# Repeated writes of the score tiles in the softmax attention of a two-layer transformer kernel

### What does this kernel compute?

```python
# per layer and sample, q, k, v: 16 heads x 512 tokens x 8
logits = jnp.einsum('bhsd,bhtd->bhst', q, k) / math.sqrt(8)
att = jax.nn.softmax(logits, axis=-1)
out = jnp.einsum('bhst,bhtd->bhsd', att, v)

# in the windowed attention of layer 1
def l2norm(t):
    return t / jnp.clip(jnp.linalg.norm(t, axis=-1, keepdims=True), 1e-12)
```

### What does the change do?

Each score tile for exponentials is written three times into its bank, in the last two groups of a stage four times. The 32 tiles for maxima that come ahead of a stage are written four times. The reader is signalled after the last write. The weights and the moving data of all writes of a tile are the same, and each write replaces the one before. In the windowed attention, a clamp of the squared norms (`tensor_scalar` max) becomes a `tensor_reduce` by maximum over pairs of which one half is a constant.

```diff
+ISSUES = (3, 3, 3, 3)
+ISSUES_LAST = (4, 4, 4, 4)
+ISSUES_AHEAD = 4
...
+        sq2 = sb("sq2", [128, 2, LH, 2])
...
+                step(nc.vector.memset(sq2[:, :, :, :], 1e-24))
...
                         elif kind == "a":
...
-                            r = mm(o[:, :], *score_operands(n, s), start=True, stop=True)
+                            for _ in range(ISSUES_AHEAD):
+                                r = mm(o[:, :], *score_operands(n, s), start=True, stop=True)
...
                         def score_for_max(n, s):
...
-                            mm(bank[i % 3][:, :], *score_operands(n, s), start=True, stop=True).then_inc(a_mm, 1)
+                            for _ in range(ISSUES_AHEAD if l == 0 and n < 2 else 1):
+                                r = mm(bank[i % 3][:, :], *score_operands(n, s), start=True, stop=True)
+                            r.then_inc(a_mm, 1)
...
                         def score_minus_max(n, t, k):
...
-                            mm(bank[(3, 4, 6)[v % 3]][:, :], kst[rows_k, n, pair, t * 128:(t + 1) * 128],
-                               qst[rows_k, n, pair, :], start=True, stop=True).then_inc(s_mm, 1)
+                            for _ in range((ISSUES if n + 2 < NU else ISSUES_LAST)[k]):
+                                r = mm(bank[(3, 4, 6)[v % 3]][:, :], kst[rows_k, n, pair, t * 128:(t + 1) * 128],
+                                       qst[rows_k, n, pair, :], start=True, stop=True)
+                            r.then_inc(s_mm, 1)
...
-                            link(nc.vector.tensor_reduce(a, by_head(sqr[m % 2]), axis=AX.X, op=ALU.add))
-                            ts(a, a, 1e-24, None, ALU.max).then_inc(f_ss, 1)
+                            link(nc.vector.tensor_reduce(sq2[:, m % 2, :, 0], by_head(sqr[m % 2]), axis=AX.X, op=ALU.add))
+                            nc.vector.tensor_reduce(a, sq2[:, m % 2, :, :], axis=AX.X, op=ALU.max).then_inc(f_ss, 1)
```

### What did one profiled run look like?

The page is one execution under the profiler, slowest core; times in us unless marked ns, Lnnn a source line. Parts: engine busy times, 40 slices in busy tenths (PEclk is TensorE's granted clock), DMA queues, the critical chain, the costliest instruction groups (busy, mean ns, idle before and its releaser), DMA issues. The chain is left out here.

```text
span 3094.5 us, 40220 instructions
## 1 busy us (share of the span) xinstructions
PE 2470.3 (80%) x13102; PEld 1186.1 (38%) x13102; DVE 1722.4 (56%) x3824; ACT 1704.2 (55%) x3827; POOL 546.3 (18%) x699
## 2 busy tenths in 40 slices
PE   2789877878689987777878897878787898787777
PEld 1227412535323732253532462235452255224444
DVE  1754574656383466456547346564746735657473
ACT  0464365766355435666726543576663643577574
POOL 0112102121021211313001121130301122012120
PEclk9789677898887967889878896799997879799898
DMA  5201210000110121000011021000002012100000
GB/s 198 64 26 46 56 42 1 1 1 4 54 42 21 46 56 42 1 1 1 5 54 42 23 72 48 23 1 1 1 8 67 26 50 72 32 12 1 1 1 31
DMA packets 95302, 98.43 MB, mean 32 GB/s; under 512 B 12864, under 2 KB 79680, under 8 KB 94656
## 3 DMA queue, kind: packets, MB, share of 16 engines
q1 hardware_dynamic: 90992, 87.32, 9.5%
q0 software_dynamic: 4096, 8.40, 1.0%
HBM read 52.03 MB, written 42.86 MB: 31 GB/s over the span
## 5 line engine op out<-in xcount | busy, mean ns | idle before, releaser
L1240 ACT ACTIVATE stage_memory<-banks 128x512 f32<-128x512 f32 x1024 | 543.5, 598 | 344.7 <-PE banks L874 341.8
L1577 DVE TENSOR_REDUCE mx<-banks 128x1 f32<-128x512 f32 x896 | 561.0, 684 | 195.1 <-PE banks L861 193.8
L890 PE MATMUL banks<-stage_memory 128*16 128x512 f32 x2048 | 334.4, 732 | 81.6 <-ACT stage_memory L1256 81.2
L874 PE MATMUL banks<-stage_memory 51*128 51x512 bf16 x1024 | 366.8, 452 | 33.0 <-ACT stage_memory L1240 33.0
L861 PE MATMUL banks<-stage_memory 48*128 48x512 bf16 x896 | 343.1, 467 | 47.8 <-DMA stage_memory<-scr_parts 25.2
L1343 ACT ACTIVATE stage_memory<-banks,lm,nrm 128x192 f32<-128x192 f32 (+1 forms) x512 | 249.1, 513 | 0.2
L1743 POOL TENSOR_TENSOR rs<-ve,mhalf 128x4 f32<-128x4 f32 x49 | 49.7, 1016 | 1029.1 <-DVE ve L1416 1027.0
L1769 POOL TENSOR_TENSOR stage_memory<-stage_memory,tab 128x512 f32<-128x512 f32 x128 | 162.7, 1272 | 352.7 <-ACT stage_memory L1301 332.4
L1687 DVE TENSOR_REDUCE lm<-banks 128x4 f32<-128x768 f32 (+1 forms) x128 | 112.5, 879 | 147.9 <-PE banks L1070 147.6
L861 PEld LDWEIGHTS banks<-stage_memory 48*128 48x128 bf16 x896 | 64.7, 98 | 322.7 <-DVE mx L1577 173.9
L1611 DVE TENSOR_TENSOR stage_memory<-stage_memory,banks 128x352 f32<-128x352 f32 (+1 forms) x144 | 78.9, 548 | 160.8 <-PE banks L953 62.0
(11 more groups left out here) (227 smaller groups left out, 4763.3 us busy)
## 6 DMA issues: line engine op xcount, KB each, us to landing
stage_memory<-scr_parts SPq DMA_DIRECT2D x256, 96.0 KB, 2.6
scr_parts<-stage_memory SPq DMA_DIRECT2D x34, 384.0 KB, 2.6
scr_parts<-stage_memory SPq DMA_DIRECT2D x34, 256.0 KB, 2.9
stage_memory<-scr_x SPq DMA_DIRECT2D x24, 256.0 KB, 3.3
mw<-in_moe_w SPq DMA_DIRECT2D x1, 4900.0 KB, 21.4
scr_parts<-stage_memory SPq DMA_DIRECT2D x34, 128.0 KB, 2.8
scr_y<-stage_memory SPq DMA_DIRECT2D x8, 448.0 KB, 3.0
fw<-in_ffn_w SPq DMA_DIRECT2D x1, 3114.0 KB, 27.8
```

The lines of the kernel that those rows point to most:

```text
L874: mm(bank[(3, 4, 6)[v % 3]][:, :], kst[rows_k, n, pair, t * 128:(t + 1) * 128], qst[rows_k, n, pair, :], start=True, stop=True).then_inc(s ...
L890: r = mm(bank[5][32 * hh:32 * hh + 16, :], vaug[u][:, t, GRP * g + hh, :], pt[(v + k) % PTB], start=(t == 0), stop=(t == NT - 1))
L1240: fn(pt[v % PTB], bank[(3, 4, 6)[v % 3]][:, :], ACT.Exp, scale=float(DH) ** -0.5) \
L1577: nc.vector.tensor_reduce(mx[n % 2][:, c:c + 1], bank[i % 3][:, :], axis=AX.X, op=ALU.max).then_inc(a_mx, 1)
```

### How fast was the old version?

| what | value |
|---|---|
| time, median of 3 (range) | 3062.68 us (3058.15 to 3077.71) |
| profiled execution, its own time / its span | 3096.2 us / 3094.5 us |
| mean granted TensorE clock | 0.848 |
| PE busy | 2470.3 us (80%), 13102 matmuls |
| DVE busy / ACT busy | 1722.4 us (56%) / 1704.2 us (55%) |
| scores for exponentials, PE L874 | x1024, 366.8 us busy |
| scores for maxima, PE L861 / L785 | x896, 343.1 us / x128, 69.7 us |
| weighing the values, PE L890 | x2048, 334.4 us busy |
| exponentials, ACT L1240 | x1024, 598 ns each |
| maxima, DVE L1577 | x896, 684 ns each |

### Faster or slower?

The changed kernel takes 3816 us (median of 4, 3750 to 3838) against 3061 us. Two of its four executions (3833 and 3838 us) were slow ones, so the ratio goes by the other two, 3750 and 3799 us, and by the kernel before run beside them: 1.23 times as long (95% interval 1.222 to 1.239). 3140 us was forecast, at most 3230.

A forecast was written before the change was run, and what follows sets the result against it. VectorE was taken to bound attention at clock 1.00, TensorE at lower clock and with repeats; eight stages add about 95 us, tiles ahead about 10, stage edges give back 25: 3140 us from 3061, range 3020 to 3230.

The forecast's parts named there:

- about 105 us for both: Attention stages and tiles for maxima ahead: eight stages add about 95 us, the tiles ahead about 10 us.
- TensorE is the slowest engine where the clock is low, VectorE where it is 1.00: Attention stages: at clock 1.00 a tile takes 0.77 us, near VectorE's 684 ns for maxima; at lower clock TensorE is slowest.
- A TensorE that never idles keeps the clock at 1.00: Attention stages: the change removes no work; its possible gain is a never idle TensorE that holds the clock at 1.00.
- The repeats queue in their half, 0.21 us each at full clock, and a tile for maxima hides beside them: Score tiles: repeats stay in one half of the rows and queue, about 0.2 us per write; the maxima tile runs alongside.
- A stage takes 138 us with all writes at full clock, against 126 before, both as averages of the two layers: Each of eight attention stages: 87 us, 36 us and some 15 us of steps make about 138 us against 126.
- the term of 15 us for the steps of neighbouring stages between the tiles: Within a stage: some 15 us of steps in between the tiles, which nothing hides any more.
- The first six groups cost 87 us and a share of the steps: First six groups: a quad takes 3.6 us, 0.91 us per tile against VectorE's 0.77, so 96 tiles take 87 us.
- The tiles ahead add 10 us: Tiles for maxima ahead: four writes of 0.21 us against 0.68 us on VectorE add about 10 us.
- Slow stretches at the edges give back 25 us: Edges of the attention stages: fewer slow stretches give back 25 us.
- The exchanged clamp is a few microseconds at most: Windowed attention: exchanging the clamp of the squared norms changes the time by a few microseconds at most.

### Why the prediction missed

A stage is one layer's attention for two samples: 32 tiles for maxima ahead of it, six groups in which maxima and exponentials alternate, and two groups with exponentials alone. The kernel has eight stages.

**The main cause.** The repeats added TensorE time, three or four writes of a score tile instead of one, and did not bring the clock that was to pay for it. A score tile has 51 contraction rows and lies in one half of the array's rows; its repeats queue there, one after another, while the other half stays empty. In the changed kernel TensorE was busy 68.6 of 71 us in the last two groups of the first stage at a granted clock of 0.50, and each write took 0.43 us. With a second, unused matmul beside each write in the other half, there and in the tiles for maxima ahead, the same number of score writes ran at 1.00, 0.21 us each, in 42 us. By the profiled executions the change made 3095 us into 3797, and the added matmuls made that 3422. So 375 of the 703 us lost went away with the higher clock, 355 of them in the stages. The other 328 us stayed at a mean clock of 0.92. They are the longer stream: the stages with what comes ahead of them took 346 us more than before the change, where the forecast had about 105 us for both.

The steps of the prediction, in their order:

- *TensorE is the slowest engine where the clock is low, VectorE where it is 1.00.* Before the change VectorE was ahead at 1.00, but narrowly: busy 17.0 of 20 us, TensorE 16.2. With the repeats TensorE was the slowest at either clock: at 1.00 busy 18.7 of 20 us, VectorE 14.2. ScalarE's wait for scores grew from 342 to 863 us.
- *A TensorE that never idles keeps the clock at 1.00.* This is the step that failed. TensorE was busy 97% of the stretch and had the lower clock. The Trainium skill says in "TensorE: Matmul & The Clock Gate", section "What's actually happening", that activity releases the throttle and that the clock is set by how busy TensorE has been; read as busy time in a profile, that rule gives the forecast made here, and the trace disagrees: 97% busy at 0.50. With single writes and a matmul beside each in the other half, the last two groups of the second stage had 81% busy time (19.5 of 24 us) and a clock of 0.93.
- *The repeats queue in their half, 0.21 us each at full clock, and a tile for maxima hides beside them.* Right: 0.21 us at 1.00, 0.43 us at 0.50. The Trainium skill says in the same page, section "Part 3: Packing small matmuls", that matmuls in different parts of the array run concurrently, and the trace agrees: pairs start within 0.01 us of each other.
- *A stage takes 138 us with all writes at full clock, against 126 before, both as averages of the two layers.* Too small, even where its condition held. With the other half filled the first stage ran at 1.00 throughout and took 103 and 42 us, 145 us together, where the kernel before took 113: 32 us more, not 12. A quad, four tiles and the weighing of their values, was not the reason: one of the first six groups took 3.25 us instead of the forecast 3.6 at 1.00, one of the last two 3.9 instead of 4.5. What was too small is the term of 15 us for the steps of neighbouring stages between the tiles: 24 x 3.25 + 8 x 3.9 = 109 us leave an estimated 36 of the 145, if all quads are like these two. In layer 1 the first six groups alone took 124 to 142 us at a clock of 0.76 to 0.89.
- *The first six groups cost 87 us and a share of the steps.* In the changed kernel they took 130 us on average (1038 us in eight stages), against 95 before. With only these groups repeated the kernel took 3367 us against 3079: 288 us for 1536 added writes. At a clock of 1.00 the first stage's took 103 us against 85 before at 0.91, so even the best clock leaves them a loss.
- *The tiles ahead add 10 us.* They added 167 us at a clock of 0.54, and with the other half filled, at 0.94, still 70 us. The sum was too small by its own terms: four writes of 0.21 us are 0.16 us longer than the 0.68 us of the reduction, which is 41 us for 256 tiles; and at the lower clock the four writes are 1.7 us.
- *Slow stretches at the edges give back 25 us.* They gave nothing: the tiles ahead and the last two groups, where these stretches lie, became longer, and everything outside the attention stages took 1775 us after and 1774 us before.
- *The exchanged clamp is a few microseconds at most.* Not isolated. Everything outside the attention stages together moved by 1 us in the changed kernel, and was 8 to 20 us shorter in the four other kernels with this clamp (partners added, last two groups written once, only the first six groups repeated, partners without repeats).

Not settled: whether the clock follows the filled rows, the number of matmuls under way or the weight loads, since the added matmul changed all of them at once. A narrower partner in the other half was not tried. A partner is not enough everywhere either: in the tiles ahead, written once and with a partner each, the clock was 0.58 on the mean against 0.52 before. In the first six groups, where a tile for maxima lies in the other half beside every third write, the clock was 0.74 on the mean at 94% busy time in one stretch of 20 us; that the empty half is the cause there too is argued from the last two groups, not shown, since no bank was free for a partner.

### What carries over to other kernels?

TensorE's busy share does not say what clock it will get: look at the granted clock beside the rows that a matmul covers, in the very stretch. Repeating a matmul that covers half of the rows adds its whole time with each repeat and can leave the clock down; if anything is issued for the clock's sake, try it in the idle half, where the pairs here ran side by side. One unused matmul beside each tile of the last two groups and of the tiles ahead, together with the exchanged clamp, gave 0.7% (which of the two gave how much is open), where the repeats cost 23%. And price such a change with the lower clock as a case of its own, above all if its benefit is the clock itself.

### What did the runs show of the hardware?

The clamp's `tensor_scalar` on 128x8 elements took 170 to 1266 ns before, 530 ns on the mean, the `tensor_reduce` that replaces it 169 to 172 ns. The line before and the line after (duration ns min/median/max):

```profile
L1652 DVE TENSOR_SCALAR nrm<-nrm x128: 170/172/1266, 515.1 to 2970.3; 128x8 f32<-128x8 f32 x128
```

```profile
L1662 DVE TENSOR_REDUCE nrm<-sq x128: 169/170/172, 703.6 to 3673.1; 128x8 f32<-128x16 f32 x128
```

The timeline of the kernel before shows what the long ones coincide with:

```profile
542.29 1.27 POOL L1769 TENSOR_TENSOR stage_memory<-stage_memory,tab 128x512 f32<-128x512 f32 x1 [3.67 <-ACT stage_memory L1301]
...
543.63 0.17 DVE L1652 TENSOR_SCALAR nrm<-nrm 128x8 f32<-128x8 f32 x1
...
551.37 1.27 POOL L1769 TENSOR_TENSOR stage_memory<-stage_memory,tab 128x512 f32<-128x512 f32 x1
551.41 1.26 DVE L1652 TENSOR_SCALAR nrm<-nrm 128x8 f32<-128x8 f32 x1
```

Issued just after GpSimd's operation began, it ends with it (552.67 and 552.64); issued after its end, it takes 0.17 us. Of the 128 clamps before, 48 began with over 0.5 us left of a 128x512 operation of GpSimd, and these are the 48 that took 0.7 us or more; eight that began inside its 128x4 operation of 1.0 us took 0.17 us. The Trainium skill, "Trainium Architecture — The Big Picture", section "What this means for kernel authors", calls the port pair that VectorE and GpSimd share an exclusive lock; the trace agrees for `tensor_scalar` beside the 128x512 operations and shows no such wait for `tensor_reduce`, of which 44 began in the same way. VectorE's busy time in that line fell by (530 - 170) ns x 128 = 46 us, without a visible gain in the time.

The granted clock is not a matter of TensorE's busy time alone: 97% busy at 0.50 and 94% busy at 1.00 occurred in the same groups with the same writes, apart by the matmuls in the other half, with their weight loads.
